# First attention of a four-stage model on one core: outputs computed features-major, denominators from 32-column matmuls, state kept in PSUM

## The chip, the core and the metric

The kernel runs on one core of a Trainium2 chip. The metric is the device time of one launch in microseconds (us), the median of the runs shown. The profiled execution gives the trace.

## The reference, cut to what matters

Four stages follow each other, each added to x after a layer norm: a linear attention, a mixture of experts, a landmark attention, and the experts again. The change is in the first one alone. x is (4, 1024, 256) in float32, so there are 4096 tokens, and 16 heads have 16 features each.

```python
q, k, v = heads(ln(x) @ Wq.T + bq), heads(ln(x) @ Wk.T + bk), heads(ln(x) @ Wv.T + bv)
q, k = elu(q) + 1, elu(k) + 1
numerator   = q @ cumsum(k outer v)        # causal, per head
denominator = max(q . cumsum(k), 1e-6)
x = x + (numerator / denominator) @ Wo.T + bo
logits = ln(x) @ router_w.T + router_b     # top 2 of 16 experts, then slots in DRAM
```

The causal sums run inside each of the 4 batches of 1024 tokens, which are 8 tiles of 128 tokens.

## The kernel before, in words

The first attention is `linear_attention`. It walks over 32 tiles of 128 tokens in a pipeline written out by hand: `step(it, ...)` of each engine does stage LX (layer norm) of tile it, LA (query, key, value) of tile it-1, LB (scores, heads, state) of tile it-2, LC (output product, second norm) of it-3, LD and LE (router logits) of it-4 and it-5. The order of the statements in `step` is the order in which an engine runs them; semaphores tie the engines together. Each engine has one queue and works strictly in that order. Each 8 tiles form a turn: the router's work for one turn (32 small VectorE steps, `routing.vector`) is strewn over the steps of the next one by `route(k, ...)`, in four of the eight steps (u = 4 to 7), and ends in `routing.scatter` on GpSimd, two indirect DMAs a tile. The 8 tiles of a turn of LB are one batch.

What one tile costs TensorE before (all float32, `a_` names): the transposes of `xln`, `o`, `xr` and of the keys; 8 products for query and key (`b_qk`), 2 of 256 columns for the values (`b_v`) and 2 for the output (`b_c`); the scores in four groups of two products, each on 32 rows of the array (`scores`, `qm` against `phi`, 256 columns), two row groups side by side; then `heads`, one product per head with the masked scores `sc` (128 x 128) as the stationary operand and the head's 17 columns of `vaug` (16 values and a one, which yields the denominator) moving; 2 products with the carried `state`, and 2 that make the state's increment (136 columns). VectorE masks the scores in four pieces of 512 columns, takes `den` and `rec` (16 columns each), multiplies to `o` (256), and keeps the state in SBUF (`stmp`, `state`).

GpSimd's order in a step before is: `rstd` of the first norm, then the scatters of an earlier tile, then `qm`, then `rstd2`, then a copy of `xr`. A scatter waits for the router's chain of its turn.

TensorE, VectorE and ScalarE run the eight steps of a turn in a loop (tiles 8 to 31) in the kernel before.

## Time and profile before

| | us |
|---|---|
| median of 3 runs | 2269.93 (2265.41 to 2346.21) |
| profiled execution | 2287.35, of which the span of instructions is 2285.6 |
| TensorE busy | 2038.3 (89%) |
| VectorE busy | 1192.4 (52%) |
| ScalarE busy | 807.0 (35%) |
| GpSimd busy | 831.3 (36%) |
| mean granted TensorE clock | 0.927 |

Times in a trace count from the span's start. The first attention fills the span's first 500 us: its first matmul starts at 15.7 us, and the transposes of the last tile's first norm at 441.4 us. A clock of 1.00 is 2.4 GHz, 0.50 is 1.2 GHz. A float32 matmul of the program stands in the trace as two MATMUL records and two LDWEIGHTS records, a transpose as one.

### The profile page before, as it was taken

The numbers are of one execution on the slowest core, as the hardware profiler recorded it, in microseconds if no ns is written. First come the engines' busy times: TensorE is split into PE (matmuls) and PEld (weight loads), VectorE is DVE, ScalarE is ACT, GpSimd is POOL, SyncE is SP. The second block draws the span as 40 slices with busy tenths as digits, with TensorE's granted clock in tenths as the row PEclk, the third lists the DMA queues.
The fourth block names the chain that finished last, engine by engine and source line by source line (L and its number), as shares of the span: only waits on it lengthen the run. The fifth ranks groups of instructions, "written<-read, shape, count | busy, mean of one in ns | idle before, by whom it ended". The sixth has DMA issues, their size and how long they took to land. (4 is left out here: it accounts for less than half of the span.)

```text
span 2285.6 us, 43030 instructions
## 1 busy us (share of the span) xinstructions
PE 2038.3 (89%) x16520; PEld 1815.9 (79%) x16520; DVE 1192.4 (52%) x3132; ACT 807.0 (35%) x1456; POOL 831.3 (36%) x631
## 2 busy tenths in 40 slices
PE   6999999956999999984999899999984799999998
PEld 4887878746999999984776777776763699999998
DVE  2666666633444444433457557657564444444443
ACT  1232222203555444432232232332321445554443
POOL 1122333344555555540101131131213455555664
PEclk8898999957999999997898899999997899999999
DMA  9400000013444444424000010010001444444442
GB/s 373 176 11 15 29 29 33 28 63 111 122 110 121 124 124 124 107 30 134 1 2 10 10 40 10 15 35 19 23 25 43 120 112 122 110 120 124 124 113 23
DMA packets 108510, 175.28 MB, mean 77 GB/s; under 512 B 13776, under 2 KB 89040, under 8 KB 106320
## 3 DMA queue, kind: packets, MB, share of 16 engines
q1 hardware_dynamic: 79184, 135.32, 17.7%
q0 software_dynamic: 29184, 38.03, 8.7%
q8 instruction: 93, 1.52, 0.3%
q14 instruction: 49, 0.40, 0.1%
HBM read 104.31 MB, written 69.01 MB: 76 GB/s over the span
## 5 line engine op out<-in xcount | busy, mean ns | idle before, releaser
L972 PE MATMUL psum<-g_e_w_high,g_e_hT_high 128*128 128x256 f32 x640 | 182.8, 286 | 8.0 <-DVE g_e_y L1074 4.0
L972 PE MATMUL psum<-f_e_w_high,f_e_hT_high 128*128 128x256 f32 x640 | 182.6, 285 | 8.0 <-DVE f_e_hT_low L1062 4.1
L1001 ACT ACTIVATE f_e_h<-psum,expert_b 128x640 f32<-128x640 f32 x128 | 101.9, 796 | 241.8 <-PE psum L959 241.8
L1001 ACT ACTIVATE g_e_h<-psum,expert_b 128x640 f32<-128x640 f32 x128 | 101.9, 796 | 241.2 <-PE psum L959 241.2
L973 PE MATMUL psum<-g_e_w_low,g_e_hT_high 128*128 128x256 f32 x640 | 179.3, 280 | 0.0
L974 PE MATMUL psum<-g_e_w_high,g_e_hT_low 128*128 128x256 f32 x640 | 179.3, 280 | 0.0
L973 PE MATMUL psum<-f_e_w_low,f_e_hT_high 128*128 128x256 f32 x640 | 179.2, 280 | 0.0
L974 PE MATMUL psum<-f_e_w_high,f_e_hT_low 128*128 128x256 f32 x640 | 179.1, 280 | 0.0
L957 PE MATMUL psum<-f_e_tokT_high,f_e_w_high 128*128 128x320 f32 x512 | 163.0, 318 | 1.5 <-DVE f_e_tokT_low L1032 1.5
L957 PE MATMUL psum<-g_e_tokT_high,g_e_w_high 128*128 128x320 f32 x512 | 162.8, 318 | 1.5 <-issue 1.5
L959 PE MATMUL psum<-f_e_tokT_high,f_e_w_low 128*128 128x320 f32 x512 | 159.0, 311 | 0.0
L958 PE MATMUL psum<-f_e_tokT_low,f_e_w_high 128*128 128x320 f32 x512 | 159.0, 310 | 0.0
L959 PE MATMUL psum<-g_e_tokT_high,g_e_w_low 128*128 128x320 f32 x512 | 158.8, 310 | 0.0
L958 PE MATMUL psum<-g_e_tokT_low,g_e_w_high 128*128 128x320 f32 x512 | 158.7, 310 | 0.0
L1062 DVE TENSOR_TENSOR f_e_hT_low<-f_e_h,f_e_hT_high 128x640 fp32r<-128x640 f32 x128 | 103.9, 822 | 89.1 <-ACT f_e_hT_high L1005 87.0
L1062 DVE TENSOR_TENSOR g_e_hT_low<-g_e_h,g_e_hT_high 128x640 fp32r<-128x640 f32 x128 | 103.9, 822 | 88.4 <-ACT g_e_hT_high L1005 86.3
L381 PEld LDWEIGHTS psum<-a_vaug,a_sc 128*128 128x128 f32 x1024 | 133.9, 203 | 16.2 <-issue 11.3
L902 POOL TENSOR_TENSOR f_e_w_low<-expert_w,f_e_w_high 128x2048 fp32r<-128x2048 f32 x16 | 73.6, 4597 | 194.7 <-ACT f_e_w_high L1011 194.7
L902 POOL TENSOR_TENSOR g_e_w_low<-expert_w,g_e_w_high 128x2048 fp32r<-128x2048 f32 x16 | 73.6, 4600 | 193.9 <-ACT g_e_w_high L1011 193.9
L917 POOL DMA_INDIRECT out<-g_e_y,g_e_row_at x80 | 127.4, 1593 | 37.3 <-issue 21.0
L917 POOL DMA_INDIRECT x_middle<-f_e_y,f_e_row_at x80 | 127.3, 1592 | 37.2 <-issue 21.2
L381 PE MATMUL psum<-a_vaug,a_sc 128*128 128x17 f32 x1024 | 134.5, 265 | 0.8 <-DVE a_sc L503 0.8
(275 smaller groups left out, 5415.9 us busy)
## 6 DMA issues: line engine op xcount, KB each, us to landing
expert_w<-in_w SPq DMA_DIRECT2D x64, 1024.0 KB, 9.2
slots_dram<-a_zero SPq DMA_DIRECT2D x2, 10400.0 KB, 47.3
f_e_tok<-slots_dram SPq DMA_DIRECT2D x16, 650.0 KB, 10.5
g_e_tok<-slots_dram SPq DMA_DIRECT2D x16, 650.0 KB, 10.4
x_tokens_a<-in_x SPq DMA_DIRECT2D x4, 1024.0 KB, 9.8
x_middle<-x_tokens_a SPq DMA_DIRECT2D x8, 512.0 KB, 2.9
x_tokens_b<-x_middle SPq DMA_DIRECT2D x4, 1024.0 KB, 9.1
out<-x_tokens_b SPq DMA_DIRECT2D x8, 512.0 KB, 2.9
```

Of the source, the lines that this page charges most:

```text
L381: ins = pe.matmul(b_o[:, 17 * h:17 * h + 17], sc[:, 4 * g + j, :], vaug[:, q, h, :], start=False, stop=(h == NH - 1), skip_group_check=True)
L902: pool.tensor_tensor(w1_low[:, :, :], w1b[:, :, :], w1_high[:, :, :].bitcast(F32), ALU.subtract).then_inc(w1_split, 1)
L917: pool.indirect_dma_start(out=target[:, :], out_offset=bass.IndirectOffsetOnAxis(ap=row_at[:, v, t:t + 1], axis=0), in_=y[:, v, t, :], in_ ...
L957: pe.matmul(out, high, tokT_high[:, v, k, s], start=(k == 0), stop=False)
L958: pe.matmul(out, high, tokT_low[:, v, k, s], start=False, stop=False)
L959: ins = pe.matmul(out, low, tokT_high[:, v, k, s], start=False, stop=(k == KD - 1))
L972: pe.matmul(out, high, w2_high[:, v, c, :], start=(c == 0), stop=False)
L973: pe.matmul(out, high, w2_low[:, v, c, :], start=False, stop=False)
L974: ins = pe.matmul(out, low, w2_high[:, v, c, :], start=False, stop=(c == KF - 1))
L1001: act.activation(h[:, c % RING, :].rearrange("p (a b) -> p a b", a=2), psum[:, 2 * (c % 2):2 * (c % 2) + 2, 0:HALF], ACT.Gelu, bias=b1b[:, ...
L1062: dve.tensor_tensor(hT_low[:, c, :], h[:, c % RING, :], hT_high[:, c, :].bitcast(F32), ALU.subtract).then_inc(h_split, 1)
```

## The change

The heads are turned round. `heads(u, q, half)` takes 32 columns of `vz` (the values of two heads, with zeros beside them) or of the constant `ones` as the stationary operand, and streams the masked scores (128 columns) past them, so that the output comes out with features on partitions, in the four 32-partition bands of bank `b_o`: numerators in its columns 0 to 255, denominators, already repeated for each feature, in columns 256 to 511. That makes 32 matmuls a tile of 128 rows by 32 columns, four column tiles in turn, where 16 stood. The transpose of `o` is gone, since the result is `oT` already. `scores` issues four 32-row products at a time into four banks, and `mask` treats four banks (1024 columns) with one VectorE instruction, twice a tile. `carried` does the carried state's part in 16 matmuls of 32 rows by 32 columns, and none at a batch's first tile. The state's sums stay in PSUM for the 8 tiles of a batch (bank `b_st`), in 8 column-tiled matmuls of 80 columns a tile; VectorE copies the wanted blocks out with two small multiplications. `den` and `rec` are now 256 columns wide. The bias `bias_o` is added by GpSimd ahead of time (`biased`). The keys' transposes moved to the step's head, and ScalarE copies both pairs with one instruction (`turned`). The banks of `y`, `v`, logits and counts now share the four score banks, with waits to match. TensorE's loop is unrolled (`loop=False`), and GpSimd's scatters stand last in its step.

Removed lines are left out of this excerpt:

```diff
+        vz = B.sb("a_vz", [P, 2, 2 * PR, 80])
+        ones = B.sb("a_ones", [P, 2, 32])
+        sc = B.sb("a_sc", [P, 2, PR, 2, P])
+
+        state = B.sb("a_state", [P, KD, 2, 32])
+        den = B.sb("a_den", [P, 256])
+        rec = B.sb("a_rec", [P, 256])
+        oT = B.sb("a_oT", [P, 2, KD, P])
...
+        b_t, b_qk, b_o, b_st = [core.bank[i] for i in range(4)]
+        b_s = [core.bank[4 + r] for r in range(PR)]
+        s_all = core.psum[:, 4:8, 0:256]
+        b_y, b_v, b_logits, b_counts = b_s[0][:, 256:512], b_s[1][:, 256:512], b_s[2][:, 256:272], b_s[3][:, 256:512]
...
+                    if live(LC):
+                        i, q = it - LC, (par + LC) % 2
+                        at_least(pool, x_chain, 4 * i + 4)
+                        pool.tensor_tensor(rstd2[:, q:q + 1], mv2[:, q, 1:2], core.minus_half[:, :], ALU.pow).then_inc(r_rstd, 1)
                     if live(LX):
                         i = it
                         at_least(pool, ln_chain, 3 * i + 3)
                         pool.tensor_tensor(rstd[:, par:par + 1], mv[:, par, 1:2], core.minus_half[:, :], ALU.pow).then_inc(ln_rstd, 1)
+                        pool.wait_ge(xln_ready, i + 1)
+                        pool.tensor_tensor(x[:, i, :], x[:, i, :], bias_o[:, :], ALU.add).then_inc(biased, 1)
+                    if live(LA):
+                        i, q = it - LA, (par + LA) % 2
+                        at_least(pool, phi_ready, i + 1)
+                        at_least(pool, s_psum, 8 * (i - 1))
+                        for half in range(2):
+                            ins = pool.tensor_tensor(qm[:, q, half, :, :], phi[:, q, half:half + 1, :].to_broadcast([P, 2, P]),
+                                                     cst[:, C_PARITY:C_PARITY + 2].unsqueeze(2).to_broadcast([P, 2, P]), ALU.mult)
+                        ins.then_inc(qm_ready, 1)
+                    if live(LC):
+                        i, q = it - LC, (par + LC) % 2
+                        at_least(pool, xr_ready, i + 1)
+                        pool.tensor_copy(xn_all[:, i, 0:256], xr[:, q, :]).then_inc(xr_kept, 1)
                         pool.wait_ge(xr_kept, k + 1)
                         routing.scatter(pool, k)
...
+                    if live(LA) or live(LB):
+                        parts = slice(0 if live(LA) else 1, 2 if live(LB) else 1)
+
+                        at_least(act, turned_psum, it - LA + 1)
+                        at_least(act, v_psum, min(it, NT + LA) - LA - 1 if isinstance(it, int) else it - LA - 1)
+                        at_least(act, st_psum, it - LB - 1)
+                        act.activation(turned[:, par, parts, :, :], b_t[:, :].rearrange("p (n k t) -> p n k t", n=2, k=KD)[:, parts, :, :],
+                                       ACT.Copy).then_inc(turned_ready, 1)
...
+                def scores(i, q, half):
+                    for r in range(PR):
+                        rows32 = slice(32 * r, 32 * r + 32)
+                        pe.matmul(b_s[r][:, 0:256], phi[rows32, q, 2 + half, :], qm[rows32, q, half, :, :],
+                                  start=True, stop=True).then_inc(s_psum, 1)
+
+                def carried(u, q):
+
+                    for half in range(2):
+                        for kind in range(2):
+                            at = 256 * kind + P * half
+                            for r in range(PR):
+                                rows32 = slice(32 * r, 32 * r + 32)
+                                pe.matmul(b_o[rows32, at:at + P], state[rows32, half, kind, :], phi[rows32, q, half, :],
+                                          start=(half == 0 and kind == 0), stop=False, skip_group_check=True)
+
+                def heads(u, q, half):
+                    fresh = (u - LB) % 8 == 0 and half == 0
+                    for odd in range(2):
+                        for kind in range(2):
+                            at = 256 * kind + P * half
+                            for r in range(PR):
+                                mine = vz[:, q, PR * half + r, 32 * odd:32 * odd + 32] if kind == 0 else ones[:, odd, :]
+                                ins = pe.matmul(b_o[32 * r:32 * r + 32, at:at + P], mine, sc[:, half, r, odd, :],
+                                                start=(fresh and odd == 0 and kind == 0), stop=(half == 1 and odd == 1),
+                                                skip_group_check=True)
+                    return ins
...
+                    at_least(pe, s_ready, 2 * min(max(it - LB, 0), NT) if isinstance(it, int) else 2 * (it - LB))
+                    at_least(pe, v_ready, min(it - LA, NT) if isinstance(it, int) else it - LA)
                     if live(LC):
                         i, q = it - LC, (par + LC) % 2
                         at_least(pe, o_ready, i + 1)
+                        at_least(pe, x_chain, 4 * (i - 1) + 1)
                         for k in range(KD):
+                            ins = pe.matmul(b_y, oT[:, q, k, :], wo[:, k, :], start=(k == 0), stop=(k == KD - 1))
+                        ins.then_inc(y_psum, 1)
+                    if live(LE):
+                        i = it - LE
+                        at_least(pe, xrT_ready, i + 1)
+                        at_least(pe, logits_read, i)
+                        if u == DONE + 2 and live(LE + GT + 1):
+                            routing.count(pe, turn - 1, b_counts)
+                        for k in range(KD):
+                            ins = pe.matmul(b_logits, xrT[:, k, :], rw[:, k, :], start=(k == 0), stop=(k == KD - 1))
+                        ins.then_inc(logits_psum, 1)
+                    if live(LB):
+                        i, q = it - LB, (par + LB) % 2
+                        at_least(pe, qm_ready, i + 1)
+                        scores(i, q, 0)
                     if live(LA):
                         i, q = it - LA, (par + LA) % 2
+                        at_least(pe, turned_ready, it - LA + 1)
                         at_least(pe, er_ready, i)
                         for g in range(4):
                             for k in range(KD):
+                                ins = pe.matmul(b_qk[:, P * g:P * g + P], wqk[:, k, P * g:P * g + P], turned[:, par, 0, k, :],
                                                 start=(k == 0), stop=(k == KD - 1))
                         ins.then_inc(qk_psum, 1)
+                    if live(LB):
+                        i, q = it - LB, (par + LB) % 2
+                        at_least(pe, o_ready, i)
+                        at_least(pe, st_ready, i)
+                        if (u - LB) % 8 != 0:
+                            carried(u, q)
+                        at_least(pe, s_ready, 2 * i + 1)
+                        if live(LC):
+                            at_least(pe, x_chain, 4 * (it - LC) + 1)
+                        if live(LE):
+                            at_least(pe, logits_read, it - LE + 1)
                         if u == DONE + 2 and live(LE + GT + 1):
+                            routing.wait_counts_taken(pe, turn - 1)
+                        scores(i, q, 1)
+                        heads(u, q, 0)
+                        at_least(pe, turned_ready, it - LA + 1)
+                        for half in range(2):
+                            for r in range(PR):
+                                ins = pe.matmul(b_st[32 * r:32 * r + 32, 80 * half:80 * half + 80],
+                                                turned[:, par, 1, half, 32 * r:32 * r + 32], vz[:, q, PR * half + r, :],
+                                                start=((u - LB) % 8 == 0 and half == 0), stop=(half == 1), skip_group_check=True)
+                        ins.then_inc(st_psum, 1)
                     if live(LD):
                         i, q = it - LD, (par + LD) % 2
                         at_least(pe, xr_ready, i + 1)
+                        if live(LA) or live(LB):
+                            at_least(pe, turned_ready, it - LA + 1)
+                        at_least(pe, xrT_ready, i)
                         for k in range(KD):
+                            ins = pe.transpose(b_t[:, P * k:P * k + P], xr[:, q, P * k:P * k + P], ident)
                         ins.then_inc(xrT_psum, 1)
                     if live(LB):
                         i, q = it - LB, (par + LB) % 2
+                        at_least(pe, s_ready, 2 * i + 2)
+                        heads(u, q, 1).then_inc(o_psum, 1)
+                    if live(LA):
+                        i, q = it - LA, (par + LA) % 2
+                        if not live(LB):
+                            if live(LC):
+                                at_least(pe, x_chain, 4 * (it - LC) + 1)
+                        at_least(pe, v_ready, i)
                         for k in range(KD):
+                            ins = pe.matmul(b_v, turned[:, par, 0, k, :], wv[:, k, :], start=(k == 0), stop=(k == KD - 1))
+                        ins.then_inc(v_psum, 1)
...
+                def mask(i, half):
+                    dve.wait_ge(s_psum, 8 * i + 4 * half + 4)
+
+                    at_least(dve, o_psum, i)
+                    dve.tensor_tensor(sc[:, half, :, :, :], s_all.rearrange("p r (h t) -> p r h t", h=2),
+                                      cst[:, C_CAUSAL:C_CAUSAL + P].unsqueeze(1).unsqueeze(1).to_broadcast([P, PR, 2, P]),
+                                      ALU.mult).then_inc(s_ready, 1)
...
+                        i, q = it - LB, (par + LB) % 2
+                        at_least(dve, o_psum, i + 1)
+                        dve.tensor_scalar(den[:, :], b_o[:, 256:512], DEN_EPS, None, ALU.max).then_inc(o_chain, 1)
+                        at_least(dve, o_chain, 2 * i + 1)
+                        dve.reciprocal(rec[:, :], den[:, :]).then_inc(o_chain, 1)
+                        at_least(dve, o_chain, 2 * i + 2)
+                        at_least(dve, y_psum, i - 1)
+                        dve.tensor_tensor(oT[:, q, :, :].rearrange("p k t -> p (k t)"), b_o[:, 0:256], rec[:, :], ALU.mult).then_inc(o_ready, 1)
+                    route(10, u, turn, live)
                     if live(LA):
                         i, q = it - LA, (par + LA) % 2
                         at_least(dve, v_psum, i + 1)
                         at_least(dve, st_psum, i - 1)
+                        at_least(dve, o_psum, i - 1)
+                        dve.tensor_tensor(vz[:, q, :, 0:64].rearrange("p a (c e) -> p a c e", c=4)[:, :, 0:4:3, :],
+                                          b_v.rearrange("p (a c e) -> p a c e", a=2 * PR, c=2),
+                                          bias_v[:, :].rearrange("p (a c e) -> p a c e", a=2 * PR, c=2), ALU.add).then_inc(v_ready, 1)
...
+                        sums = b_st[:, 0:160].rearrange("p (k c e) -> p k c e", k=KD, e=16)
+                        parity = cst[:, C_PARITY:C_PARITY + 2].unsqueeze(1).unsqueeze(3).to_broadcast([P, KD, 2, 16])
+                        shape = state[:, :, 0, :].rearrange("p k (c e) -> p k c e", c=2)
+                        dve.tensor_tensor(shape, sums[:, :, 0:4:3, :], parity, ALU.mult)
+                        dve.tensor_tensor(state[:, :, 1, :].rearrange("p k (c e) -> p k c e", c=2),
+                                          sums[:, :, 4:5, :].to_broadcast([P, KD, 2, 16]), parity, ALU.mult).then_inc(st_ready, 1)
```

TensorE, one step in the middle of the stage. Before, from the query and key products on:

```order
L414 MATMUL psum<-a_xlnT,a_wqk 128x128 x8
L426 MATMUL psum<-a_rw,a_xrT 128x16 x2
L376 MATMUL psum<-a_state,a_phi 128x136 x2
L381 MATMUL psum<-a_vaug,a_sc 128x17 x4
L435 MATMUL psum<-a_wv,a_xlnT 128x256 x2
L364 MATMUL psum<-a_qm,a_phi 128x256 x2
L381 MATMUL psum<-a_vaug,a_sc 128x17 x4
L364 MATMUL psum<-a_qm,a_phi 128x256 x2
L444 MATMUL psum<-a_wo,a_oT 128x256 x2
L381 MATMUL psum<-a_vaug,a_sc 128x17 x4
```

In the changed kernel, from the value product and the transposes at a step's head on:

```order
L463 MATMUL psum<-a_wv,a_turned 128x256 x2
L380 MATMUL psum<-const,a_xln 128x128 x2
L385 MATMUL psum<-const,a_phi 128x128 x2
L395 MATMUL psum<-a_wo,a_oT 128x256 x2
L404 MATMUL psum<-a_rw,a_xrT 128x16 x2
L345 MATMUL psum<-a_qm,a_phi 128x256 x4
L416 MATMUL psum<-a_turned,a_wqk 128x128 x8
L355 MATMUL psum<-a_phi,a_state 32x128 x16
L345 MATMUL psum<-a_qm,a_phi 128x256 x4
L365 MATMUL psum<-a_sc,a_vz 32x128 x4
L365 MATMUL psum<-a_sc,a_ones 32x128 x4
```

The output product (`a_wo`) moved from the step's second half to its head, ahead of the first scores; only the value product and four transposes now stand between the last `heads` and it.

GpSimd, a step in which a tile is scattered. Before:

```order
L291 COPY xn_tokens_a<-a_xr 128x256
L261 TENSOR_TENSOR a_rstd<-a_mv,minus_half 128x1
L775 DMA slots_dram0<-xn_tokens_a,a_r_scatter_at 18432x260 x2
L278 TENSOR_TENSOR a_qm<-a_phi,const 128x256 x2
L286 TENSOR_TENSOR a_rstd2<-a_mv2,minus_half 128x1
```

In the changed kernel:

```order
L285 COPY xn_tokens_a<-a_xr 128x256
L760 DMA slots_dram0<-xn_tokens_a,a_r_scatter_at 18432x260 x2
L263 TENSOR_TENSOR a_rstd2<-a_mv2,minus_half 128x1
L268 TENSOR_TENSOR a_rstd<-a_mv,minus_half 128x1
L271 TENSOR_TENSOR x_tokens_a<-x_tokens_a,a_bias_o 128x256
L279 TENSOR_TENSOR a_qm<-a_phi,const 128x256 x2
```

The scatter left its place ahead of `qm`, and an addition over 256 columns came in before it.

VectorE, from the second mask to the values in the changed kernel:

```order
L491 TENSOR_TENSOR a_sc<-psum,const 128x1024
L64 REGISTER_ALU
L546 TENSOR_SCALAR a_xln<-x_tokens_a,a_mv,a_rstd 128x256
L555 TENSOR_SCALAR a_xr<-x_tokens_a,a_mv2,a_rstd2 128x256
L564 SCALAR_TENSOR_TENSOR a_phi<-a_er 128x512
L570 TENSOR_SCALAR a_den<-psum 128x256
L64 ISA
L572 RECIPROCAL a_rec<-a_den 128x256
L64 REGISTER_ALU
L576 TENSOR_TENSOR a_oT<-psum,a_rec 128x256
L584 TENSOR_TENSOR a_vz<-psum,a_bias_v 128x8x2x16
```

The query and key map `a_phi` and both norms moved ahead of the denominators, and the values behind them; TensorE's next output product waits for `a_oT` and for `a_vz`.

## Rows read from the trace of the kernel before

**Rows 1.** Busy time of each engine, granted clock, DMA, in two stretches.

```profile
69.00:185.00 116.00, 115.97 (x856) 95.02 (x855) 79.08 (x249) 34.46 (x116) 25.34 (x47) 1.00 0.13 49
185.00:203.00 18.00, 18.00 (x82) 14.95 (x82) 8.05 (x27) 3.70 (x12) 1.49 (x3) 0.53 0.00 1
```

**Rows 2.** TensorE's timeline in one tile: start us, duration us, instructions.

```profile
258.68 2.05 PE L414 MATMUL psum<-a_xlnT,a_wqk 128*128 128x128 f32 x16
260.56 0.52 PE L426 MATMUL psum<-a_rw,a_xrT 128*128 128x16 f32 x4
260.93 0.71 PE L376 MATMUL psum<-a_state,a_phi 128*128 128x136 f32 x4
261.48 0.96 PE L381 MATMUL psum<-a_vaug,a_sc 128*128 128x17 f32 x8
262.29 1.11 PE L435 MATMUL psum<-a_wv,a_xlnT 128*128 128x256 f32 x4
263.33 0.70 PE L364 MATMUL psum<-a_qm,a_phi 32*128 32x256 f32 x4
263.96 1.06 PE L381 MATMUL psum<-a_vaug,a_sc 128*128 128x17 f32 x8
264.95 0.70 PE L364 MATMUL psum<-a_qm,a_phi 32*128 32x256 f32 x4
...
267.36 0.42 PE L453 MATMUL psum<-const,a_xr 128*128 128x128 f32 x2
...
267.84 0.96 PE L381 MATMUL psum<-a_vaug,a_sc 128*128 128x17 f32 x8
```

**Rows 3.** TensorE's timeline in the landmark attention: products on 64x64 tiles, and what follows.

```profile
1150.02 1.15 PE L1503 MATMUL psum<-n_q,n_pw 64*64 64x64 f32 x32
1151.10 2.05 PE L1419 MATMUL psum<-n_xlnT,n_wqk 128*128 128x128 f32 x16
```

**Rows 4.** VectorE's groups, 246 to 320 us: busy us, mean ns, idle before.

```profile
L503 DVE TENSOR_TENSOR a_sc<-psum,const 128x512 f32<-128x512 f32 x24 | 16.1, 685 | 9.7 <-PE psum L364 9.5
...
L589 DVE TENSOR_TENSOR a_o<-psum,a_rec 128x256 f32<-128x256 f32 x5 | 2.1, 425 | 0.2
...
L585 DVE RECIPROCAL a_rec<-a_den 128x16 f32<-128x16 f32 x6 | 1.5, 253 | 0.2
```

**Rows 5.** The same view over the whole span: a reciprocal of 8 columns.

```profile
L737 DVE RECIPROCAL a_r_total<-a_r_total 128x8 f32<-128x8 f32 x4 | 0.8, 203 | 0.0
```

**Rows 6.** VectorE's timeline in the tile of rows 2: the denominators.

```profile
268.84 0.17 DVE L583 TENSOR_SCALAR a_den<-psum 128x16 f32<-128x16 f32 x1 [0.21 <-PE psum L381]
```

**Rows 7.** Timeline of all engines where a turn's first scatter runs; idle in brackets.

```profile
333.94 1.15 POOL L775 DMA_INDIRECT slots_dram<-xn_tokens_a,a_r_scatter_at  x1 [10.31 <-DVE xn_tokens_a L742]
...
336.38 1.19 POOL L278 TENSOR_TENSOR a_qm<-a_phi,const 128x256 f32<-128x256 f32 x2
...
337.71 1.22 PE L364 MATMUL psum<-a_qm,a_phi 32*128 32x256 f32 x4 [5.01 <-POOL a_qm L278]
```

**Rows 8.** ScalarE's timeline: the copy that comes once a tile marks the beat.

```profile
177.13 0.38 ACT L311 ACTIVATE a_xlnT<-psum 128x256 f32<-128x256 f32 x1 [1.14 <-PE psum L395]
...
210.77 0.38 ACT L311 ACTIVATE a_xlnT<-psum 128x256 f32<-128x256 f32 x1 [1.04 <-PE psum L395]
...
244.69 0.38 ACT L311 ACTIVATE a_xlnT<-psum 128x256 f32<-128x256 f32 x1 [1.06 <-PE psum L395]
257.15 0.38 ACT L311 ACTIVATE a_xlnT<-psum 128x256 f32<-128x256 f32 x1 [1.14 <-PE psum L395]
...
332.82 0.38 ACT L311 ACTIVATE a_xlnT<-psum 128x256 f32<-128x256 f32 x1 [1.33 <-PE psum L395]
353.88 0.38 ACT L311 ACTIVATE a_xlnT<-psum 128x256 f32<-128x256 f32 x1 [1.06 <-PE psum L395]
```

**Rows 9.** TensorE's timeline in the landmark attention: an idle stretch.

```profile
1197.34 2.31 PE L1567 MATMUL psum<-n_z_blk,n_e1T 128*128 128x34 f32 x16 [1.92 <-ACT n_e1T L1391]
```

**Rows 10.** Busy time and clock (third last) just after it, as in rows 1.

```profile
1198.20:1201.60 3.40, 3.40 (x13) 2.37 (x13) 0.73 (x3) 0.00 (x0) 0.00 (x0) 0.59 0.00 0
```

304 lines of the change are left out of this document (76 added, 228 removed).

## The prediction

> **What bounds the kernel now.** I read the page's busy shares first, then the busy time by stretches, then the timelines. The experts and the landmark attention are not touched, so only the first 500 us count. There TensorE is busy without a break: 115.97 of 116 us at full clock [rows 1], while VectorE has 79 us of work. So in the steady state the tile's time is the sum of TensorE's instructions. The beat is one copy per tile: 244.69 to 257.15, 12.46 us [rows 8]. Three things lengthen it. Once a turn the first scatter waits 10.31 us on GpSimd for the router's chain; `qm` stands behind it, TensorE stands idle 5.01 us for `qm`, and then the clock is low [rows 7]. From 332.82 to 353.88 that makes 21.06 us for one tile, 8.6 too many; from 210.77 to 244.69 two tiles take 33.92, 9.0 too many [rows 8]. The third such place, behind 441 us, is alike. Together 26 us. Third, from 177.13 to 210.77 two tiles take 33.64 us, 8.7 too many [rows 8], without any idle time: 18 us busy of 18, at clock 0.53 [rows 1]. What ran there was mostly `heads` with 17 columns.
>
> The sum is made against the profiled execution's own 2287.35 us (span 2285.6), which lies 17.4 above the median of 2269.93. I take the difference off at the end.
>
> **Prices on TensorE.** From start to start [rows 2]: query and key 1.88 us (eight products), logits 0.37, one group of four `heads` 0.81, or 0.99 when the 32-row products follow. So a change between the full array and 32-row products costs 0.18. A pair of scores takes 0.63, with one such change in it. The values take 1.04, with one in it, so 0.86 bare. Four transposes 0.48. A `heads` product of 17 columns costs 0.81/4 = 0.20 although it streams almost nothing: its price is the loading of 128 x 128 weights.
>
> **What goes.** Two of four score groups if four products of 32 rows run side by side as two do now: 2 x (0.63 + 0.18) = 1.6 us a tile. The 16 `heads` products, 16 x 0.21 = 3.4. The transposes of `o` 0.24, and the state's four products 1.1 (260.93 to 261.48, twice).
>
> **What comes.** 32 `heads` products, 16 `carried` and 8 for the state, all on tiles of 32 columns, four side by side. The trace has no column tile of 32. The nearest rows are products on 64 x 64 tiles, two side by side: 16 products in 1150.02 to 1151.10, 0.0675 us each [rows 3]. Bounds: 128 float32 columns stream in 1.88/8 = 0.235 us, so with four at once 0.059, and with none at once 0.235. I take 0.0675, the measured cost of short tiled products. So 16 of them 1.08, the state 0.54.
>
> TensorE's work from the start of the output product to the last `heads`, in the new order: output 0.86, logits 0.37, change 0.18, scores 0.63, query and key 1.88, change 0.18, carried 1.08, change 0.18, scores 0.63, heads 1.08, state 0.54, change 0.18, two transposes 0.24, change 0.18, heads 1.08: 9.29 us. Then change, values 0.86 and four transposes 0.48: 1.52. Its whole work is 10.8 us, 1.6 less than 12.46. If TensorE stayed the bound, 31 tiles would give 50 us.
>
> **What is late next.** It doesn't stay the bound. The output product moved to the step's head, straight behind a VectorE chain that starts only when the last `heads` are done. Before, `den` and `rec` had 16 columns, and scores stood between. Now the chain is: from TensorE to VectorE 0.19 (267.84 + 0.81 to 268.84 [rows 2, 6]); `den` over 256 columns 0.45 (0.425 for such an instruction [rows 4], and a gap of 0.03); the reciprocal over 256 columns; `oT` 0.45; then the values 0.42, since TensorE waits for them too; back to TensorE 0.2 (taken like the way there).
>
> The reciprocal is the disputed price. 8 columns take 203 ns [rows 5] and 16 take 253 [rows 4]: 6.3 ns a column, where the mask shows (685 - 425)/256 = 1.0 [rows 4]. 256 columns are then 0.253 + 240 x 0.0063 = 1.8 us. I take 1.9, since both means are rounded by the instruction's fixed part. Bounds: below, a price like any other instruction's, 0.43; above, 16 times the whole price of 16 columns, 4.0, which the fixed part rules out.
>
> The Trainium skill, "VectorE: DVE Perf Modes", in "First, the fixed hardware budget", says that the reciprocal divides iteratively with a repeat count of 8. With eight passes for each column in place of one, an estimate from that page and the 1.0 ns above is 8 x 256 ns = 2.0 us, and the sum would rise by 0.1 us a tile; the rows agree in kind.
>
> Chain: 0.19 + 0.45 + 1.93 + 0.45 + 0.42 + 0.2 = 3.64. Beat: 9.29 + 3.64 = 12.93 us, of which TensorE is idle 12.93 - 10.81 = 2.1. At a batch's first tile `carried` is absent: -1.26/8 = -0.16 on average. VectorE's work in that beat is about 10.5 us (two masks of 1.2, norms 2 x 0.87, the chain 3.2, the rest 3), so it has little slack: between the first mask and `den` it has to do 6.5 us inside TensorE's 7.1 us. The router's steps, about 30 of 0.17 to 0.3 us in four of eight tiles, fall partly beyond that slack: I estimate 3.2 us a turn, +0.4 a tile. Mean beat 13.17, against 12.46: +0.71 x 31 = +22 us.
>
> **The scatter.** It now stands last on GpSimd, so `qm` and both `rstd` no longer queue behind it: -26 us. The router's own wait is at the step's end, when GpSimd has nothing urgent. The new bias addition costs GpSimd some 0.6 us (256 columns, as half of `qm`, 1.19/2 [rows 7]) and lies between `rstd` and `qm`, where it waits for `xln`, done before `phi`: nothing. The memsets run before the loads arrive. ScalarE's merged copy is off the path. Unrolling TensorE's loop I cost at nothing.
>
> **The clock.** The low stretch at 185 us hangs on the 17-column products, which are gone: -9 us. But TensorE now stands idle 2.1 us a tile, and more in router tiles. An idle stretch of 1.92 us [rows 9] was followed by a clock of 0.59 over 3.4 us [rows 10], which costs half of that, 1.7 us. Dense work around it may keep the clock up. Between none and 31 such losses (0 to 53 us) I take twelve, about the router tiles: +20 us.
>
> **Sum.** 2287.35 + 22 - 26 - 9 + 20 = 2294; less 17.4: 2277 us.
>
> **Rivals.** First, column tiles do not overlap. Half of it, two at a time (0.118), is 2.0 us a tile: 2340. It turns slower than before from about 0.08 us a product on.
>
> Second, the clock falls in every tile: 53 us or more in place of 20, 2310 up to 2370 if it takes a whole tile to recover. For it: the 18 us at 0.53 without idle time.
>
> Third, faster: the reciprocal costs 0.43, or the tiled products hide the changes of mode. The beat is 11.45, with router 11.5: -30, and -35 for stall and clock, without new clock losses: 2205. Against it: both reciprocal rows.
>
> Fourth, the stall of the scatter only moves to the next step's `rstd2`: the 26 us stay, 2303.
>
> **Chances.** Forecast's case 0.55 (its own range 2238 to 2315), column tiles in series 0.10, two at a time 0.09, clock 0.13, faster 0.09, stall 0.04. The range leaves out the series and part of the third case and of the clock's: 2210 to 2355. No change means within 2%, 2224.5 to 2315.3, about what a measurement of this kernel can tell. Faster 0.10; slower 0.30 (series, two at a time, most of the clock's case, a tail of the forecast); same 0.60.
>
> **What would show it.** The beat of the copy once a tile: 12.9 us, some 14 in router tiles. The reciprocal's group near 1.9 us. `heads` blocks of 16 near 1.1 us, 3.8 if in series. TensorE idle about 2 us before the output product, ended by VectorE's values. No 5 us wait for `qm`. A clock near 0.93 in the stretch. What would make me wrong: a column price above 0.08 us, a reciprocal below 1 us, a clock at half for tiles on end.

## The result, and the profile after

The changed kernel takes 2251.09 us (median of 12 runs, 2243.0 to 2265.81), the kernel before 2276.02 (12 runs, 2265.41 to 2346.21): ratio 0.991, 95% interval 0.9884 to 0.9936. In two later sets beside it the ratio was 0.9924 (0.9892 to 0.9955) and 0.9919 (0.9895 to 0.9944). I had forecast 0.3% slower. It is 0.8 to 0.9% faster, which is inside 2% and clearly not nothing. The profiled execution took 2263.53 us, its span 2261.8. Medians here are taken over all executions, while the ratios and their intervals leave out those that are over 1.5% above the fastest of the same kernel, so a ratio is not quite the quotient of two medians.

The steady turns gained nothing. ScalarE's copy once a tile, now of both transposes, marks the beat of the kernel after (the time from one tile to the next):

```profile
58.92 0.60 ACT L313 ACTIVATE a_turned<-psum 128x512 f32<-128x512 f32 x1 [2.12 <-PE psum L385]
...
215.85 0.60 ACT L313 ACTIVATE a_turned<-psum 128x512 f32<-128x512 f32 x1 [2.18 <-PE psum L385]
229.21 0.60 ACT L313 ACTIVATE a_turned<-psum 128x512 f32<-128x512 f32 x1 [2.13 <-PE psum L385]
241.69 0.60 ACT L313 ACTIVATE a_turned<-psum 128x512 f32<-128x512 f32 x1 [2.12 <-PE psum L385]
...
325.09 0.60 ACT L313 ACTIVATE a_turned<-psum 128x512 f32<-128x512 f32 x1 [2.18 <-PE psum L385]
...
420.53 0.60 ACT L313 ACTIVATE a_turned<-psum 128x512 f32<-128x512 f32 x1 [2.12 <-PE psum L385]
```

Tiles 16 to 24 take 325.09 - 215.85 = 109.24 us; before, 353.88 - 244.69 = 109.19 [rows 8]. The 109.19 hold a stall of 8.6 us, so an undisturbed tile has become slower: 12.46 us before, 13.39 in the mean of tiles 4 to 31 after. The same marks of the kernel before stand at 77.45 (tile 4) and 441.80 (tile 31). So between these two executions the new kernel is 18.5 us ahead by tile 4, 28.8 by tile 16, still 28.8 by tile 24, and 21.3 by tile 31. The kernel before varies here: in another execution of it (that of the first experiment, whose edit acts only from tile 15 on) tile 4 stood at 69.28 us. The first transposes of the experts come at 497.9 us against 530.9. From there to the end the profiled execution of before is the quicker by 9 us. That part of the code is the same, and its length differs between executions (1751 to 1770 us in the profiles of this study), so I explain nothing by it.

Engines and clock, first over the start-up, then over the 27 tiles from tile 4 to 31; after, then before. A line gives the stretch and its length, the busy us of TensorE, of its weight loads, of VectorE, ScalarE and GpSimd, each with its number of records, then TensorE's granted clock and two numbers on DMA:

```profile
14.00:59.00 45.00, 34.54 (x460) 27.15 (x460) 27.13 (x73) 12.61 (x39) 12.98 (x21) 0.96 1.03 405
59.00:420.00 361.00, 303.67 (x4302) 243.88 (x4303) 258.46 (x726) 85.33 (x273) 129.99 (x194) 0.89 0.13 49
```

```profile
14.00:59.00 45.00, 37.37 (x176) 30.26 (x177) 15.58 (x48) 9.60 (x30) 5.72 (x10) 0.73 1.03 407
77.00:441.00 364.00, 353.97 (x2510) 289.53 (x2509) 242.60 (x803) 97.46 (x327) 103.81 (x165) 0.95 0.08 26
```

TensorE has 50 us less to do in these tiles, as the change means it to. They take 361 us against 364, because TensorE now stands idle 57 us, where it was 10, and because its clock is lower: 0.89 in place of 0.95.

One tile of the kernel after that ran at full clock, TensorE's timeline (the first and third line answer to [rows 2]):

```profile
110.68 1.10 PE L395 MATMUL psum<-a_wo,a_oT 128*128 128x256 f32 x4 [1.67 <-DVE a_vz L584]
...
112.71 2.05 PE L416 MATMUL psum<-a_turned,a_wqk 128*128 128x128 f32 x16
114.69 1.07 PE L355 MATMUL psum<-a_phi,a_state 32*32 32x128 f32 x32
115.69 0.71 PE L345 MATMUL psum<-a_qm,a_phi 32*128 32x256 f32 x8
116.34 0.43 PE L365 MATMUL psum<-a_sc,a_vz 128*32 128x128 f32 x8
116.58 0.40 PE L365 MATMUL psum<-a_sc,a_ones 128*32 128x128 f32 x8
116.80 0.40 PE L365 MATMUL psum<-a_sc,a_vz 128*32 128x128 f32 x8
...
119.00 1.13 PE L463 MATMUL psum<-a_wv,a_turned 128*128 128x256 f32 x4
...
122.25 1.10 PE L395 MATMUL psum<-a_wo,a_oT 128*128 128x256 f32 x4 [1.67 <-DVE a_vz L584]
```

Such a line of 8 records is one product on each of four column tiles (each product is recorded twice). From start to start they take 0.22 us: 0.055 us a product. The beat is 122.25 - 110.68 = 11.57 us, of which TensorE waits 1.67 for VectorE's chain. So its own work in this tile is 9.90 us, 2.6 less than the 12.46 of before. The chain of VectorE in the same tile:

```profile
118.34 0.68 DVE L564 SCALAR_TENSOR_TENSOR a_phi<-a_er 128x512 f32<-128x512 f32 x1
119.14 0.43 DVE L570 TENSOR_SCALAR a_den<-psum 128x256 f32<-128x256 f32 x1
119.60 1.75 DVE L572 RECIPROCAL a_rec<-a_den 128x256 f32<-128x256 f32 x1
121.39 0.42 DVE L576 TENSOR_TENSOR a_oT<-psum,a_rec 128x256 f32<-128x256 f32 x1
121.73 0.41 DVE L584 TENSOR_TENSOR a_vz<-psum,a_bias_v 128x256 f32<-128x256 f32 x1
```

And such a wait is often followed by a stretch near half clock. TensorE waited from 120.6 to 122.25 us; before 124 us the granted clock is 0.96, behind it 0.55. The eight products for query and key then take 3.20 us in place of 2.05. Read in slices of 0.85 us, the 27 tiles hold 17 such stretches, 82 us in all; there is none between 80 and 123 us.

```profile
120.61:124.03 3.42, 1.78 (x12) 1.69 (x16) 1.76 (x5) 0.60 (x1) 0.47 (x2) 0.96 0.00 0
124.10:127.50 3.40, 3.40 (x22) 2.78 (x15) 2.50 (x10) 0.00 (x0) 0.08 (x1) 0.55 0.02 8
```

### The profile page after: what moved, and what is told of

Read it like the earlier page. It is cut to its first block and busy times, and to the rows that moved or that the text cites. A ratio compares the mean times of both kernels' runs of the same rounds, so it can differ in the third digit from the quotient of the medians.

```text
span 2261.8 us, 46765 instructions
## 1 busy us (share of the span) xinstructions
PE 1964.3 (87%) x18632; PEld 1748.2 (77%) x18632; DVE 1211.0 (54%) x3036; ACT 792.9 (35%) x1393; POOL 861.5 (38%) x667
## 5 line engine op out<-in xcount | busy, mean ns | idle before, releaser
L491 DVE TENSOR_TENSOR a_sc<-psum,const 128x1024 f32<-128x1024 f32 x64 | 78.4, 1224 | 108.7 <-PE psum L345 108.7
L957 PEld LDWEIGHTS psum<-f_e_w_high,f_e_hT_high 128*128 128x128 f32 x640 | 120.6, 188 | 14.4 <-DVE f_e_y L1059 7.2
## 6 DMA issues: line engine op xcount, KB each, us to landing
f_e_tok<-slots_dram SPq DMA_DIRECT2D x16, 650.0 KB, 10.4
```

The source lines that it names most:

```text
L491: dve.tensor_tensor(sc[:, half, :, :, :], s_all.rearrange("p r (h t) -> p r h t", h=2), cst[:, C_CAUSAL:C_CAUSAL + P].unsqueeze(1).unsquee ...
L957: pe.matmul(out, high, w2_high[:, v, c, :], start=(c == 0), stop=False)
```

## The experiments

What I set out to test, theory T: the gain lies in the start-up and at the scatter's stall; in the steady turns the column tiles save TensorE's time, which VectorE's chain turns into idle time, and that idle time then lowers the clock. Sets ran on chips of their own; inside a set the runs are side by side. Of the kernel before, runs on these chips spread from 2263 to 2357 us, of the kernel after from 2243 to 2275, so ratios to before are broad and I compare by traces and within a set where I can. Four runs change the attention's output (both with wide heads, the short reciprocal, no bias), and all later stages then work on other data.

### First set: the two sides of the theory

**Scatter last, in the kernel before.** The block of the scatter on GpSimd moved behind `qm` and the copy:

```diff
-                    k = it - FROM
-                    if k >= 0:
-                        ...
-                        routing.scatter(pool, k)
                     if live(LA):
                         ...                       # qm, rstd2, copy of xr
+                    k = it - FROM
+                    if k >= 0:
+                        ...
+                        routing.scatter(pool, k)
```

> The kernel before with one part of the change alone: GpSimd issues the scatter behind the bias addition and the mask's product and copies, not ahead of them. Theory T (the gain is made of the parts outside the steady turns: start-up, the wait for the scatter at tile 15, and the stretches at half clock behind them): the wait for qm at tiles 15 and 16 (10.31 and 5.01 us before the output product) goes, and the stretch of the granted clock near half that follows at 185 to 203 us partly with it; tile 24 begins 20 to 28 us earlier than in the trace before, and the time is 2245 to 2258 (0.987 to 0.992). Rival (the column tiles and the chain are what the gain comes from, and the place of the scatter gives little, since the DMA queue takes its time later): 2268 to 2280, with the wait moved to another instruction.

Measured 2300.73 us (11 runs, 2283.76 to 2363.07), ratio 1.0084 (1.0035 to 1.0134). Neither expectation of the time holds: with this edit alone the kernel is 0.3 to 1.3% slower. The wait that it aims at is gone all the same: in the profiled execution TensorE never waits for `qm`, where it did three times before, 11.5 us in all. What took the gain back shows in the same execution, which is itself a long one of 2363 us. Its clock is already low ahead of the first scatter, at 270.7 us, so not by the edit's doing:

```profile
127.00:248.00 121.00, 121.00 (x548) 99.36 (x547) 54.46 (x170) 22.18 (x72) 14.89 (x28) 0.58 0.02 5
```

TensorE has no gap there, and a tile takes 20.5 us in place of 12.46. Why such stretches are more frequent or longer in some executions stays open, and the 0.3 to 1.3% with it. I repeated the question on top of the next edit.

**Wide heads, in the kernel before.**

```diff
-    ins = pe.matmul(b_o[:, 17 * h:17 * h + 17], sc[:, 4 * g + j, :], vaug[:, q, h, :],
+    s = min(h, 10)
+    ins = pe.matmul(b_o[:, 17 * s:17 * s + 102], sc[:, 4 * g + j, :], vaug[:, q, s:s + 6, :],
```

> The kernel before with the sixteen products of the heads streaming 102 columns in place of 17 (the values of six heads, written over each other; the attention's output is so a different one, every other instruction is the same). Theory T (the 17-column products keep TensorE's granted clock at half once it has fallen: the 31 us from 38 us and the stretch at 185 us): the clock in the first 80 us rises from a mean of 0.73 to over 0.9, tile 4 begins 10 to 18 us earlier, the time is 2250 to 2262. Rival (the low clock of the start-up comes from waits that are the same in both kernels): the same low stretches, and 2276 to 2290, the wider products costing 0 to 0.4 us per tile.

Measured 2270.70 us (10 runs, 2261.2 to 2279.27), ratio 0.9934 (0.9895 to 0.9973), 18 us under the 2289.11 of before in this set, though every `heads` product streams six times the columns. Theory T's direction and mechanism hold; the time lies 9 us above its band, which was set by the other median. The two long low stretches are gone (clock 1.00 in both); what is left of low clock lies between 26 and 38 us and behind the three waits for `qm`:

```profile
38.00:69.00 31.00, 30.73 (x228) 25.11 (x229) 21.16 (x65) 8.22 (x27) 5.89 (x11) 1.00 1.01 421
185.00:203.00 18.00, 18.00 (x133) 14.68 (x132) 12.94 (x51) 4.35 (x15) 2.55 (x5) 1.00 0.09 30
```

In the kernel before the first was at 0.50, with TensorE busy through all of it, and the second at 0.53 [rows 1]:

```profile
38.00:69.00 31.00, 31.00 (x125) 24.55 (x125) 12.61 (x38) 4.27 (x15) 3.22 (x6) 0.50 1.01 422
```

Tile 4 begins at 65.2 us, and at 65.3 in the later run with the same heads, against 77.4 and 69.3 in the two traces that have the narrow ones: 12 of the 18.5 us of the start-up by the one, 4 by the other. Its runs also spread over 18 us only. So the products of 17 columns, in both traces, once the clock had fallen, went with a clock that stayed down for 14 to 31 us; wider ones over the same weights with one that came back by 38 us.

**A short reciprocal, in the kernel after.**

```diff
+                pool.memset(rec[:, :], 1.0)       # once, at the start
-                        dve.reciprocal(rec[:, :], den[:, :]).then_inc(o_chain, 1)
+                        dve.reciprocal(rec[:, 0:16], den[:, 0:16]).then_inc(o_chain, 1)
```

> The kernel after with the reciprocal of 16 of the 256 columns of denominators (the other factors are set to 1 once, so the attention's output is a different one). Theory T (the chain denominators, reciprocal, product, values stands in the turn, and its 1.75 us leave TensorE idle, behind which the clock falls in nearly every tile): about 1.5 us leave the chain of each of 32 tiles, TensorE's wait for vz of 2 us nearly goes, and some of the falls with it; the beat of a tile falls from 13.65 to 11.5 to 12.3, the time is 2190 to 2215 (0.973 to 0.984 of after). Rival A (TensorE's own work is the bound of the turn, and its wait for vz moves to another place): 2235 to 2250. Rival B (VectorE's total work is the bound): 1.5 us of each tile too, but no change in the clock: 2200 to 2210 with a granted clock still 0.89 in the window 59 to 440.

Measured 2181.09 us (4 runs, 2175.57 to 2187.45), ratio 0.9558 (0.9494 to 0.9623). Better than theory T's band, and rival A is out. Per tile (mean from tile 4 to 31) the beat is 10.79 us against 13.39 for after. 1.5 us of the 2.6 are the reciprocal; the other 1.1 I put down to the clock, now 1.00 over these tiles, so rival B falls too:

```profile
57.00:347.00 290.00, 266.57 (x4301) 212.90 (x4302) 220.15 (x719) 85.05 (x273) 125.60 (x192) 1.00 0.17 64
```

**Eight products of constants in the wait, in the kernel after.**

```diff
+    if live(LA) and live(LC):
+        at_least(pe, er_ready, it - LA)
+        for g in range(8):
+            pe.matmul(b_qk[:, P * (g % 4):P * (g % 4) + P], wqk[:, 0, 0:P], wqk[:, 1, 0:P], start=True, stop=True)
     if live(LC):                                  # the output product
```

> The kernel after with eight products of constants of 128 columns ahead of the output product, where TensorE waits for vz (their results are written over unused; the kernel's outputs are those of after). Theory T (the falls of the clock behind that wait take back what the column tiles save): the granted clock of the window 59 to 440 rises from 0.89 to 0.95 or more, the beat falls to 12 to 12.8 us, the time is 2200 to 2235. Rival A (the falls are due to the other waits, or cost nothing since VectorE sets the turn): clock or time unchanged, 2245 to 2255. Rival B (the eight products of 0.06 to 0.11 us delay the chain itself): 2255 to 2280.

Measured 2224.99 us (4 runs, 2221.18 to 2230.9), ratio 0.9735 (0.9672 to 0.9799): as theory T said, 26 us under after's 2251 (35 to 41 under its later medians), for work that nobody needs. The price I gave these products was wrong: they take 0.24 us each, 1.95 together, and just fill the wait:

```profile
242.06 1.95 PE L391 MATMUL psum<-a_wqk 128*128 128x128 f32 x16
244.23 1.10 PE L399 MATMUL psum<-a_wo,a_oT 128*128 128x256 f32 x4 [0.21 <-DVE a_vz L588]
```

```profile
60.00:392.00 332.00, 314.97 (x4733) 262.31 (x4732) 262.06 (x726) 85.29 (x273) 124.80 (x194) 1.00 0.14 53
```

At a clock of 1.00 the mean beat is 12.32 us against 13.39. So the low clock costs the kernel after at least 1.07 us a tile, 29 us over 27 tiles, which agrees with the other 1.1 of the run before. It is a lower bound, since the products cost something themselves: plain tiles take 11.9 us here, and 11.57 in the kernel after where its clock is full.

### Second set: the stall, and the bias

**The kernel after again**, as the measure of this set.

> The kernel after unchanged, as the measure for the three kernels beside it. 2243 to 2266 as in its twelve runs, whatever the kernel before does on this chip (that one's runs spread over 80 us, since it can stay at half clock for ten tiles, and this one's over 23).

2265.92 us (10 runs, 2255.68 to 2275.45); before in this set 2290.12.

**Wide heads and scatter last, in the kernel before** (both edits above).

> The kernel before with both: heads' products that stream 102 columns (the attention's output is so a different one), and the scatter issued behind the bias addition and the mask's product and copies. Theory T: the wide products keep the granted clock from staying at half, so that the scatter's own worth shows: the three turns of 16.6, 17.9 and 21.0 us in the trace of the wide kernel become 12.6, which is 17.7 us; 2248 to 2258. Rival (GpSimd's queue makes the scatter's wait good at another instruction, as the first run with the scatter moved alone suggests, with 2301): 2265 to 2285.

Measured 2256.06 us (4 runs, 2244.12 to 2269.29), ratio 0.9845 (0.974 to 0.9951), inside theory T's band. Across sets, so only roughly, it is 15 us under the wide heads alone, and TensorE's three waits for `qm`, 11.7 us there, are gone; by the traces tile 31 begins 8.0 us earlier (416.2 against 424.2) and the experts 17.1 (489.3 against 506.4). So in the kernel before the scatter's place did matter, with VectorE's order left as it was. This kernel keeps the old tiling of the heads, and its median lies 10 us under that of the kernel after in the same set; the intervals overlap.

**No bias addition, in the kernel after.**

```diff
-    pool.tensor_tensor(x[:, i, :], x[:, i, :], bias_o[:, :], ALU.add).then_inc(biased, 1)
+    pool.memset(idle[:, :], 0.0).then_inc(biased, 1)
```

> The kernel after without GpSimd's addition of the output bias to the residual (a fill of 128x1 stands in its place, so the bias is left out of the output). Theory V (the addition runs beside VectorE's copy and phi and slows them, 0.69 to 1.22 us for phi, 0.41 to 0.59 for the copy, and these stand ahead of the denominators in the chain): 0.5 to 0.6 us leave each of 31 tiles, the turn's TensorE wait for vz shrinks by as much, 2228 to 2240. Rival (the addition's overlap costs nothing because VectorE waits for the heads' products anyway): 2245 to 2255, phi shorter and the idle time ahead of the denominators longer.

Measured 2246.24 us (4 runs, 2230.3 to 2249.28), ratio 0.9787 (0.9689 to 0.9884): 20 us under the kernel after in this set. By the traces the gain is larger where the edit acts: the experts begin at 476.0 us against 505.5, and part of these 29.5 us is lost in the stages behind, which work on other data. I expected 16 from the chain and some clock; read against this set's 2266 it is right, the band in absolute numbers was set by the other median. The mechanism shows in the kernel after, where the addition runs beside VectorE's `phi`:

```profile
239.26 0.83 POOL L271 TENSOR_TENSOR x_tokens_a<-x_tokens_a,a_bias_o 128x256 f32<-128x256 f32 x1 [1.84 <-DVE a_xln L546]
239.42 1.22 DVE L564 SCALAR_TENSOR_TENSOR a_phi<-a_er 128x512 f32<-128x512 f32 x1
```

`phi` takes 1.22 us here and 0.68 in the tile at 118.34, and `den` stands right behind it. Over the tiles it is 903 ns in the kernel after (1042 in this set's execution of it) and 680 without the addition. Most of the gain comes through the clock, though: from tile 4 to 31 TensorE is busy 287.0 us in place of 307.0, at a clock of 0.93 in place of 0.88, and idle 51.7 in place of 60.5. The Trainium skill, "SBUF — State Buffer", section "Who interferes with whom", says that a VectorE instruction with two inputs in SBUF contends with a GpSimd instruction that reads SBUF, and that one with a single input outside the two-port modes doesn't. `phi` has two such inputs: the trace agrees (1.22 against 0.68 us). The normalising copy ahead of it, to `a_xr`, has one such input and slows too, from 408 to 503 ns in the mean; no run here tells which mode it is in. The prediction left it out.

**Scatter early, in the kernel after** (back ahead of the bias and `qm`, as before).

> The kernel after with the scatter back ahead of the bias addition and the mask's product. Theory T: the waits of 5 to 10 us for qm at tiles 15, 16 and 23 come back, 18 to 26 us: 2268 to 2280. Rival (the place of the scatter is worth nothing here): 2245 to 2257.

Measured 2260.25 us (4 runs, 2253.68 to 2267.81), ratio 0.9859 (0.977 to 0.9949), 3 us above the rival's band and 6 us under the kernel after beside it. Theory T fails here: in the new kernel the scatter's place alone is worth nothing. The scatter waits 1.59 us for its record, not 10.31 [rows 7], and `qm` comes in time:

```profile
312.99 0.17 DVE L727 TENSOR_TENSOR xn_tokens_a<-a_r_gate,a_r_total 128x16 f32 x1
313.08 0.41 DVE L570 TENSOR_SCALAR a_den<-psum 128x256 f32<-128x256 f32 x1
```

```profile
313.97 1.07 POOL L760 DMA_INDIRECT slots_dram<-xn_tokens_a,a_r_scatter_at  x1 [1.59 <-DVE xn_tokens_a L727]
315.35 0.97 POOL L760 DMA_INDIRECT slots_dram<-xn_tokens_a,a_r_scatter_at  x1 [0.30 <-issue]
316.34 1.19 POOL L285 TENSOR_TENSOR a_qm<-a_phi,const 128x256 f32<-128x256 f32 x2
```

The router's record is VectorE's L727. It now comes right behind `phi` and ahead of the chain. In the kernel before it came last, behind `den`, `rec` and `o`, so the scatter waited for TensorE's last `heads` of the tile. A new theory S: this by itself is enough to cure the stall.

### Third set: a better order

**Bias late, in the kernel after:**

```diff
-    pool.wait_ge(xln_ready, i + 1)                # ahead of qm
-    pool.tensor_tensor(x[:, i, :], x[:, i, :], bias_o[:, :], ALU.add).then_inc(biased, 1)
     ...                                           # qm, copy of xr
+    pool.wait_ge(xln_ready, i + 1)
+    pool.tensor_tensor(x[:, i, :], x[:, i, :], bias_o[:, :], ALU.add).then_inc(biased, 1)
```

> The kernel after with GpSimd's addition of the output bias moved behind the mask's product and the copy of xr, so that it runs beside VectorE's denominators and reciprocal and no longer beside its copy and phi. Theory V (what costs is that the addition overlaps the copy and phi, 20 us of 2266 when it was taken out): phi falls to 0.69 us and nothing else in the chain grows, 2243 to 2255 (ratio to the kernel before 0.975 to 0.986). Rival A (the addition slows whatever VectorE does beside it): the reciprocal grows past 1.75 us or the masks past 1.22 us and the time stays at 2250 to 2270. Rival B (the residual's addition comes to wait for the late bias): 2265 to 2285.

Measured 2233.14 us (4 runs, 2225.23 to 2236.69), ratio 0.9779 (0.966 to 0.9899): theory V, and 10 us lower than its band. No kernel after ran beside it; the traces have a mean beat of 12.64 us here, and of 13.39 to 13.61 in three executions of the kernel after, each on another chip. The addition now runs beside the reciprocal, which has one input and stays at 1.75 us, while `phi` is back at 678 ns:

```profile
L573 DVE RECIPROCAL a_rec<-a_den 128x256 f32<-128x256 f32 x29 | 50.8, 1753 | 1.0
L565 DVE SCALAR_TENSOR_TENSOR a_phi<-a_er 128x512 f32<-128x512 f32 x28 | 19.0, 678 | 0.0
```

**Scores in the wait, in the kernel after.** `b_y` and `b_logits` moved to the transposes' bank with waits to match, and the order changed, here in words for the code:

```diff
+    logits product            # with a wait for turned
+    scores(i, q, 0)           # was behind the output product
     output product
-    logits product
-    scores(i, q, 0)
 VectorE:
     den
+    vz                        # was behind oT
     rec
     oT
-    vz
```

> The kernel after in another order, all of its work kept: TensorE issues the router's product and the first scores ahead of the output product, where it now waits for VectorE's chain; VectorE adds the values' bias ahead of the reciprocal; the output product and the logits go to the bank of the transposes, since the scores' four banks are being read then. Theory L (the turn is one loop through two engines, TensorE idle 2 us for vz and VectorE idle 1.8 us for the first scores; neither is full): 0.45 + 0.64 us of TensorE's work move into its idle time and VectorE's idle time ahead of the first mask goes, the beat falls by 1.0 to 1.8 us, the time is 2205 to 2235. Rival A (TensorE's idle time stays 1 us or more in one piece and the clock falls as often): 2235 to 2250. Rival B (VectorE's total work is the bound): its idle time is under 0.3 us per tile and the beat no shorter than 12.5: 2240 to 2260.

Measured 2201.36 us (4 runs, 2198.03 to 2204.34), ratio 0.9656 (0.9542 to 0.977): just under theory L's band. TensorE no longer waits for the chain in one piece:

```profile
203.57 0.38 PE L385 MATMUL psum<-const,a_phi 128*128 128x128 f32 x2
204.73 0.59 PE L397 MATMUL psum<-a_rw,a_xrT 128*128 128x16 f32 x4 [0.78 <-ACT a_turned L313]
205.25 0.71 PE L345 MATMUL psum<-a_qm,a_phi 32*128 32x256 f32 x8
206.15 1.13 PE L410 MATMUL psum<-a_wo,a_oT 128*128 128x256 f32 x4 [0.19 <-DVE a_oT L597]
```

```profile
59.00:363.00 304.00, 271.99 (x4305) 215.75 (x4305) 259.02 (x726) 84.99 (x273) 127.28 (x193) 0.99 0.16 58
```

The mean beat is 11.29 us, the clock 0.99, with the full reciprocal and all the work of the kernel after.

**Both.**

> The kernel of the run before it with the bias addition moved as in the first of this set. If the two costs are separate they add: 8 to 20 us less than that kernel, 2190 to 2225. Rival (with VectorE no longer idle, the addition slows something in its chain wherever it stands): the same time as that kernel within 5 us.

Measured 2190.58 us (4 runs, 2189.1 to 2203.14), ratio 0.9623 (0.9499 to 0.9747), beat 11.2 us. 11 us less by the medians, which would be the first expectation. But the beats give only 0.1 us a tile of it, and the experts begin 2.5 us earlier (433.0 against 435.5), which is the rival: the rest of the difference between the two traces lies in stages that the edit doesn't touch. So most of the bias's cost was gone already.

**Both, and three products of constants** in what is left of the wait.

> That kernel again with three products of constants of 128 columns where TensorE still waits ahead of the output product; outputs unchanged. Theory T (what idle time is left still lowers the clock in some tiles): clock of the window 59 to 440 up by 0.02 or more, 5 to 20 us less than without them. Rival (the wait is gone, so that they only add 3 x 0.11 us to each tile): 5 to 10 us more.

Measured 2200.16 us (4 runs, 2193.25 to 2203.43), ratio 0.9651 (0.9537 to 0.9765): the rival. The clock was 0.99 and could gain hardly anything, and the products made the plain beat 11.3 in place of 10.9.

### Fourth set: one chip for the gap, and the stall's cause

> The kernel after unchanged, as the measure for the two beside it: 2245 to 2275.

> The reordered kernel with the late bias addition again, now beside the kernel after: 2187 to 2205, so 50 to 75 us under it, each tile's beat near 11.2 us in place of 13.4 to 13.6. Rival (part of that gap lay between the chips of the two earlier sets): 20 to 45 us.

The kernel after 2259.56 us (10 runs, 2251.22 to 2268.21), the reordered one 2192.19 (4 runs, 2187.58 to 2198.69), ratios to before 0.9919 and 0.9621 (0.9552 to 0.969). 67 us between them on one chip, as theory said: the rival that it lay between chips is out.

**Record late, in the kernel after**: scatter early as above, and the call that issues L727 moved on VectorE:

```diff
-                    route(9, u, turn, live)
                     ...                           # den, rec, oT
+                    route(9, u, turn, live)
                     route(10, u, turn, live)
```

> The kernel after with the scatter back ahead of the mask's product on GpSimd, and VectorE's last router instruction of a turn back behind the denominators' chain, where the kernel before has it. Theory S (the stall went because VectorE writes the router's record ahead of the chain, wherever the scatter stands): GpSimd's scatter waits 3.5 to 5 us in place of 1.6, qm is ready some 2 us after TensorE wants it, at the three places tiles 16, 24 and 32; in the trace a wait of TensorE for qm of 1.5 to 3 us at each, and 5 to 15 us more in time than after. Rival (the stall of the kernel before came from elsewhere, such as its tile order or the low clock): waits for qm under 0.5 us and the time of after within 5 us.

Measured 2272.57 us (10 runs, 2259.21 to 2282.55), ratio 0.9945 (0.9902 to 0.9988), 13 us more than the kernel after beside it by the medians; the two intervals overlap, and in the traces the experts begin 8.6 us later (511.3 against 502.7). The waits for `qm` are back. Waits that TensorE spent, 180 to 460 us, in total, times and longest:

```profile
PE psum L395 <- DVE a_vz L584: 46.7, 20, 3.2
PE psum L345 <- POOL a_qm L285: 7.1, 3, 2.7
```

and where it happens:

```profile
323.55 1.07 POOL L760 DMA_INDIRECT slots_dram<-xn_tokens_a,a_r_scatter_at  x1 [4.32 <-DVE xn_tokens_a L727]
...
325.91 1.19 POOL L285 TENSOR_TENSOR a_qm<-a_phi,const 128x256 f32<-128x256 f32 x2
327.15 1.24 PE L345 MATMUL psum<-a_qm,a_phi 32*128 32x256 f32 x8 [2.05 <-POOL a_qm L285]
```

In the same stretch of the run with the scatter early alone, TensorE's waits for `qm` came to 0.3 us. So theory S is shown: an early record is enough. The late record brings back 7.1 us of waits, the longest 2.7, where the kernel before had 11.5 and 5.0; why not all of it is open. The mirror image, the scatter last with a late record, is what both runs with the scatter moved in the kernel before have, and they show no wait for `qm` either. So each of the two orders is enough by itself.

## Why the prediction was wrong

The forecast was 2277 us from 2294 in the profiled execution's time, +0.3%; measured -0.9%, 25 to 27 us away. The time lies inside the range, on the other side of no change. Against the profiled executions the sum is 31 us too high (+7 forecast, -24 measured). By the marks of the tiles 18.5 of them are the start-up, 13 the tiles 4 to 31 and 9 those behind, and the untouched stages give 9 back. Step by step:

- **The step that failed: "The clock. The low stretch at 185 us hangs on the 17-column products, which are gone: -9 us."** The link to these products was right, and I applied it to one of the places where it shows. The start-up holds a longer stretch, 31 us at 0.50, right ahead of the first line of [rows 1]. The trace of before had it, and the sum put it at nothing without a reason. By tile 4 it came to 18.5 us, 12 of them seen again with the wide heads alone. A term of that size turns 2294 into 2276, against 2287 before: from slower to faster. It is one pair of executions, though. Against the other trace with narrow heads the lead by tile 4 is 10.4 us, so how much of the 18.5 is the kernel's and how much that execution's bad luck stays open.
- **"The scatter. It now stands last on GpSimd ...: -26 us."** The stall did go. Its size in the sum I can't check to the us: 10.3 us came between tiles 4 and 16 and 11.7 between tile 31 and the experts, stalls and low clock together. The cause I gave is only one of two. In the new kernel scatter early costs nothing (2260 against 2266 us), and scatter early with the record late costs 13 by the medians: VectorE's new order, which the prediction doesn't mention, cures the stall by itself. In the kernel before GpSimd's order alone ends the waits for `qm` too, so either is enough.
- **"Column price 0.0675", "the change between ... costs 0.18": mis-sized.** 0.055 us a product, just under the bound of 0.059. From the output product to the values' product I had 9.29 + 0.18, it took 119.00 - 110.68 = 8.32. The six changes of 0.18 are mostly not there: query and key to `carried` to scores are 1.98, 1.00 and 0.65 from start to start.
- **The chain.** Reciprocal 1.75 us against 1.9, `den` 0.43, `oT` 0.42, `vz` 0.41: right. The values' start to the output product took 3.25 us against 3.46 (3.64 less the change of 0.18 that I put between). Beat at full clock 11.57 against 12.93, TensorE idle 1.67 against 2.1. The mechanism "what is late next" is shown by the short reciprocal: 2.6 us a tile, and 70 us under the kernel after by medians of different sets.
- **"The new bias addition ...: nothing."** Wrong. It slows `phi`, which stands ahead of `den` in the chain, the wait grows and the clock is low more often: 20 us in one set by leaving it out, seen again by moving it.
- **"Between none and 31 such losses I take twelve: +20 us."** At least 29 us by the run with constants, 1.07 us in the mean of every tile, between the forecast's case and the clock's rival: the low stretches were 17, and seven of them twice as long as the one I priced. The errors in the steady turns partly cancel: forecast 13.17 + 20/31 = 13.8 us a tile, measured 13.39.
- **Rivals.** Column tiles in series or in pairs: out (0.055). Stall moves to `rstd2`: out. Clock in every tile: out as it stood, since it fell 17 times in 27 tiles and the cost is nearer 1.1 us a tile than 1.7, but nearer the truth than my twelve. Faster by a cheap reciprocal: out, by its reason. "It turns slower than before from about 0.08 us a product on" doesn't follow from the sum, which lies 7 us above before already at 0.0675.
- **The median.** I took 17.4 us off for a median of three runs. Over 12 runs it was 2276.02, 6 us higher; the ratio doesn't depend on it.

What stays open: why the start-up gained 18.5 us where wide heads gave 12 (5.1 of the 6.3 between them are there by tile 2, 36.16 against 41.24 us); and what starts the long low stretches that the kernel before has in some executions and not in others. One trace shows their size, 121 us at 0.58, and its spread of 94 us goes with them. That no kernel with wide or tiled products spread over more than 26 us within a set is seen, not explained.

## What to carry to other kernels

Look for a loss everywhere in the span, the start-up included, before crediting a change with curing it in one place. When work is taken off the busiest engine, follow the loop through the others: here 2.6 us of TensorE's work went from a tile and 1.7 of them turned into waiting for a chain with a 1.75 us reciprocal, and the waiting lowered the clock of what followed; putting the scores and logits into that wait, and a two-input addition on GpSimd beside the reciprocal and not beside `phi`, made 0.8% into 3.8%. Where an in-order queue waits for a record, look at both ends: where the record is written, and where it is waited for. Here either would have done.

## What the runs showed of the hardware that I had not expected

- Four column tiles of 128 x 32 with float32 data: 0.055 us a product of 128 columns, no more than a quarter of a full product's 0.235, weight loads included. Their loads run beside the products before them: those of 116.47 to 116.71 us beside the products of 116.34 to 116.77. The Trainium skill's rule that loads overlap only over different row groups ("TensorE: Matmul & The Clock Gate", "The mechanism") doesn't hold here: these tiles all have 128 rows.
- Kernels with sixteen products of 17 columns a tile, behind a fall of the clock: half clock for 31 us without a gap, and in another execution 0.58 over 121 us. The same with 102 columns: full clock over the first stretch, in both traces.
- A reciprocal of 256 columns takes 1753 ns, of 16 columns 253: (1753 - 253)/240 = 6.25 ns a column.
- GpSimd's addition beside `phi`: up from 0.68 to 1.22 us; beside a reciprocal of one input: no change at 1753 ns.
- 1.95 us of useless products in a 2 us wait bring the clock from 0.89 to 1.00 and the time down by 26 us or more.
